# Linear attention and gated FFN on one core: another order of the K steps, rounding by 1,024 columns

**Profile.** How to read it: one execution, slowest core, us unless ns; L and a number is a source line. 1 busy time by engine, 2 the same in 40 slices (tenths; PEclk the granted TensorE clock), 3 DMA queues, 4 the chain that set the end, 5 groups by cost and what they waited for, 6 DMA issues and landing times.

```text
span 465.2 us, 5797 instructions
## 1 busy us (share of the span) xinstructions
PE 433.8 (93%) x2070; PEld 199.7 (43%) x2078; DVE 257.8 (55%) x435; ACT 205.3 (44%) x386; POOL 176.1 (38%) x206
## 2 busy tenths in 40 slices
PE   2879888699998999999999999999999999999995
PEld 1334334244454444444444444444444444444442
DVE  5887788877789797946345401343640134355116
ACT  4655765553677755944235341014435111353410
POOL 2598898777553333706200072120006413000400
PEclk9989999799999999999999999999999999999999
DMA  7952017022022222021400000140000005000002
GB/s 249 332 203 55 24 50 243 2 92 90 1 92 91 92 91 84 8 90 53 130 1 0 0 1 0 35 147 1 0 2 0 0 1 182 1 0 0 1 0 90
DMA packets 15436, 29.48 MB, mean 63 GB/s; under 512 B 1712, under 2 KB 1712, under 8 KB 15408
## 3 DMA queue, kind: packets, MB, share of 16 engines
q1 hardware_dynamic: 15408, 29.12, 19.1%
HBM read 24.92 MB, written 4.19 MB: 63 GB/s over the span
## 4 chain that ended last, share of the span: by engine, by line
PE 79%; DVE 8%; ACT 6%; issue 4%; POOL 2%; DMA 1%; SPq 0%; DVEq 0%; ACTq 0%; POOLq 0%
PE ring_b L1117 32%; PE ring_a L1117 29%; PE ring_b L1187 8%; PE ring_b L1186 8%; DVE msum L818 2%; DVE work L834 1%; DMA raw<-w_qk_t 1%; DVE bn L705 1%; ACT fu L578 1%; ACT yy L547 1%; ACT xt_lo L528 1%; ACT xt_hi L527 1%; DVE wg L826 1%; DVE wu L826 1%; ACT wd L563 1%
## 5 line engine op out<-in xcount | busy, mean ns | idle before, releaser
L610 ACT ACTIVATE work<-ring_a,ngs 128x512 f32<-128x512 f32 x48 | 33.0, 687 | 112.5 <-PE ring_a L1117 112.5
L1117 PE MATMUL ring_b<-xt_hi,wu 128*128 128x512 f16 x192 | 72.8, 379 | 0.6 <-DVE wu L826 0.6
L1187 PE MATMUL ring_b<-wd,fu 128*128 128x512 bf16 x192 | 72.8, 379 | 0.4
L1117 PE MATMUL ring_b<-xt_lo,wu 128*128 128x512 f16 x192 | 72.8, 379 | 0.0
L1117 PE MATMUL ring_a<-xt_lo,wg 128*128 128x512 f16 x192 | 72.8, 379 | 0.0
L1117 PE MATMUL ring_a<-xt_hi,wg 128*128 128x512 f16 x192 | 72.8, 379 | 0.0
L1186 PE MATMUL ring_b<-wd,fu 128*128 128x512 bf16 x184 | 69.7, 379 | 0.9 <-ACT wd L563 0.9
L923 DVE TENSOR_TENSOR fu<-work,fu 128x512 f16<-128x512 f32 x36 | 24.9, 692 | 63.8 <-ACT fu L616 63.8
L1117 PE MATMUL ring_b<-fu 128*128 128x512 f16 x192 | 48.1, 404 | 3.4 <-DVE ring_b L860 3.4
L958 DVE TENSOR_TENSOR raw<-ring_b,ds_row 128x512 f32<-128x512 f32 x16 | 10.9, 690 | 70.3 <-PE ring_b L1187 70.2
L466 POOL TENSOR_TENSOR qtmp<-x_in,cosf 128x512 f32<-128x512 f32 x4 | 5.6, 1390 | 97.1 <-ACT x_in L589 97.1
(11 more groups left out here) (132 smaller groups left out, 778.5 us busy)
## 6 DMA issues: line engine op xcount, KB each, us to landing
x_in<-x SPq DMA_DIRECT2D x16, 256.0 KB, 3.2
raw<-x SPq DMA_DIRECT2D x16, 256.0 KB, 2.7
out<-yy SPq DMA_DIRECT2D x16, 256.0 KB, 2.1
raw<-gate_w SPq DMA_DIRECT2D x3, 1024.0 KB, 5.2
raw<-up_w SPq DMA_DIRECT2D x3, 1024.0 KB, 5.3
raw<-down_w SPq DMA_DIRECT2D x3, 1024.0 KB, 5.2
raw<-w_qk_t SPq DMA_DIRECT2D x4, 256.0 KB, 5.2
raw<-w_qk_t SPq DMA_DIRECT2D x1, 1024.0 KB, 6.1
```

The lines of the kernel that those rows point to most:

```text
L610: nc.scalar.activation(silu_g[:, n % 2, :], ring_a[a % NA][:, :], ACT.Silu, scale=ngs[:, i:i + 1])\
L1117: last = pe.matmul(dst, lhs, rhs, start=start and n == 0, stop=stop and n == len(terms) - 1)
L1187: last = pe.matmul(dst[:, :], fu_lo[:, i, c:c + P], wd[:, i, :], start=False, stop=(i == IB - 1))
```

**Starting point.**

| what | value |
| --- | --- |
| time, median of 3 runs (lowest, highest) | 468.47 us (466.18, 468.94) |
| profiled execution: its time, its span | 467.03 us, 465.2 us |
| busy over the span: PE, DVE, ACT, POOL | 433.8, 257.8, 205.3, 176.1 us |
| 16 to 60 us: busy PE, DVE, ACT, POOL of 44 us; granted clock | 39.46, 35.30, 25.81, 38.08; 0.96 |
| 60 to 100 us: the same, of 40 us | 32.73, 32.44, 22.86, 31.26; 0.91 |
| 100 to 140 us: the same, of 40 us | 40.00, 30.23, 23.50, 27.45; 1.00 |
| VectorE, one first rounding operation of 128x512 (`msum`) | 886 ns mean |
| VectorE, one `weight_low` block | 890 ns mean |
| VectorE, one low half of x (`xn_low`) | 880 ns mean, 16 to 170 us |
| GpSimd, epsilon addition (`veps`), 128x1 | 356 ns mean |

**Reference program.**

```python
def _L0_attn_ref(X, W_in, b_in, W_out, b_out):
    ...
    QKV = jnp.einsum('bsd,ed->bse', X, W_in) + b_in
    Q, K, V = jnp.split(QKV, 3, axis=-1)
    rot_dim = D // 2
    Q = rope(Q, rot_dim)
    K = rope(K, rot_dim)
    A = jnp.sum(feature_map(K) * V, axis=-2)      # feature_map: x / max(norm(x), 1e-12)
    Y = A[:, None, :] * Q
    Y = jnp.einsum('bsd,ed->bse', Y, W_out) + b_out
    return Y + X

def _quantized_matmul(x, w, scale):
    wq = w.astype(jnp.float8_e4m3fn).astype(x.dtype)
    y = jnp.einsum('bsi,io->bso', x, wq)
    return y * scale

def _L0_ffn_ref(...):                             # 512 -> 1536 -> 512
    gate = jax.nn.silu(_quantized_matmul(x, gate_w, gate_scale))
    up = _quantized_matmul(x, up_w, up_scale)
    fuse = gate * up
    return _quantized_matmul(fuse, down_w, down_scale)

x = L0_attn_X
xn = _layernorm(x, axis=-1)
s = _L0_attn_ref(xn, ...)
g = _silu(_L0_ffn_ref(xn, ...))
x = x + s * g
```

**Patch.** In a K step ACT makes the high half of K tile t-1 at the head of its list instead of after the transposes. VectorE takes that tile's low half ahead of its sum, and adds epsilon itself. GpSimd makes the low half of x for one tile in four instead of one in two. A pair of weight blocks is rounded by operations of 1,024 columns in place of two of 512. The tables of how many blocks are squared and rounded in which step are new (in K steps 4 to 11 six blocks instead of eight, two more in step 15), and the query weights' halves are made one block a step, the low ones in steps 12 to 15 instead of two each in 12 and 13.

```diff
-ROUND_K = [0] * 4 + [1] * 8 + [0] * 4
-ROUND_POST = [5]
-ROUND_GU = [2, 2, 2] + [1] * 9
-ROUND_Q = [1] * KC
+ROUND_K = [0] * 4 + [2, 0, 2, 0, 2, 0, 0, 0, 0, 0, 0, 2]
+ROUND_POST = [4]
+ROUND_GU = [2, 2, 2, 2, 0, 2, 2, 0, 2, 0, 0, 2]
+ROUND_Q = [0, 2, 0, 2]
...
-UP_K = [0] * 3 + [1] * 8 + [0] * 4 + [1]
-UP_POST = [2, 1, 1, 2]
-UP_GU = [2, 2] + [1] * 10
+UP_K = [0] * 2 + [1] * 8 + [0] * 5 + [1]
+UP_POST = [2, 2, 1, 1]
+UP_GU = [2, 2, 1, 1, 2, 1, 1, 1, 0, 1, 0, 1]
...
-UP_END = [3]
+UP_END = [4]
...
         def low_by_pool(t):
 
-            return t >= TPC and t % 2 == 1
+            return t >= TPC and t % 4 == 1
...
             def rsqrt_var(t):
                 pool.wait_ge(stats_ready, t + 1)
-                n = done(pool.tensor_scalar(veps[:, t:t + 1], mv[:, t, 1:2], LN_EPS, 1.0, ALU.add, ALU.mult))
-                pool.wait_ge(pool_done, n)
...
                 pool.tensor_tensor(k[:, 0, :], rot[:, 0, 0, :], rot[:, 1, 1, :], ALU.subtract).then_inc(k_rotated, 1)
-                pool.tensor_tensor(k[:, 1, :], rot[:, 0, 1, :], rot[:, 1, 0, :], ALU.add).then_inc(k_rotated, 1)
                 pool.wait_ge(pool_done, m)
                 pool.tensor_scalar(krn[:, t:t + 1], krn[:, t:t + 1], 1e12, KHAT_UP, ALU.min, ALU.mult)\
                     .then_inc(krn_ready, 1)
+                pool.tensor_tensor(k[:, 1, :], rot[:, 0, 1, :], rot[:, 1, 0, :], ALU.add).then_inc(k_rotated, 1)
...
             for t in range(NT):
+                if t:
+                    k_high(t - 1)
                 if t + LAG < NT:
                     xn_high(t + LAG)
                 square_k(t)
                 if t + 2 < NT:
                     evacuate_turned(t + 2)
-                if t:
-                    k_high(t - 1)
                 scale_up(blocks_of(UP, t))
                 if 5 <= t < 5 + KC:
                     sum_squares("q", t - 5)
-                if t in (11, 12):
-                    weight_high("q", 2 * (t - 11), 2 * (t - 10))
+                if 11 <= t < 11 + KC:
+                    weight_high("q", t - 11, t - 10)
...
-                dve.bn_aggr(mv[:, t, :], bn6[:, t % 2, :]).then_inc(stats_ready, 1)
+                then(dve.bn_aggr(mv[:, t, :], bn6[:, t % 2, :]))
+                dve.tensor_scalar(veps[:, t:t + 1], mv[:, t, 1:2], LN_EPS, None, ALU.add).then_inc(stats_ready, 1)
...
+                n = blocks.start
+                while n < blocks.stop:
+                    width = 2 if n % 2 == 0 and n + 1 < blocks.stop else 1
+                    key, k, end = QUANT[n // KC], n % KC, n + width
+                    big = magic[:, n % NMAGIC:n % NMAGIC + width, :]
+                    added = msum[:, n % 2:n % 2 + width, :]
+                    wait_raw(dve, key, k)
+                    dve.wait_ge(scaled_up, end)
+                    if n:
+                        dve.wait_ge(rounded, n)
+                    then(dve.scalar_tensor_tensor(added, big, MAGIC_MIN, raw_of(key)[:, k:k + width, :], ALU.max,
+                                                  ALU.add))
+                    if key[0] in "gu":
+                        dve.wait_ge(squares_ready, end)
+                    dve.scalar_tensor_tensor(quantised(key, k, width), big, MAGIC_MIN, added, ALU.max, ALU.subtract)\
+                        .then_inc(rounded, width)
+                    n = end
...
             for t in range(NT):
                 if t == TPB + LAG:
-                    take_gram(0)
+                    take_gram(0, 0, 2)
                 if t + TPC < NT:
                     statistics(t + TPC)
                 if t + LAG < NT:
                     normalise(t + LAG)
+                if t == TPB + LAG:
+                    take_gram(0, 2, KC)
                 take_k(t)
                 if t:
+                    k_low(t - 1)
                     add_k(t - 1)
                 if t + LAG < NT and not low_by_pool(t + LAG):
                     xn_low(t + LAG)
-                if t:
-                    k_low(t - 1)
                 quantise(blocks_of(ROUND, t))
-                if t == 4:
+                if t == 5:
                     row_scales()
                 if t == 9:
                     add_squares("q")
-                if t == 11:
+                if t == 10:
                     piece_scale("q")
+                if t == 12:
                     q_bound()
                     add_squares("f0")
-                if t in (12, 13):
-                    weight_low("q", 2 * (t - 12), 2 * (t - 11))
-                if t == 13:
+                if 12 <= t < 12 + KC:
+                    weight_low("q", t - 12, t - 11)
+                if t == 14:
                     ffn_scale(0)
```

More of the change, by code:

```diff
@@ L800, in ffn_scale, with quantised @@
                     .then_inc(ffn_scale_ready, 1)
-            def quantised(key, k):
+            def quantised(key, k, width):
                 kind, n = key
                 if kind == "d":
-                    return wd[:, n * KC + k, :]
-                return (wg if kind == "g" else wu)[:, k, n * D:(n + 1) * D]
+                    return wd[:, n * KC + k:n * KC + k + width, :]
+                return (wg if kind == "g" else wu)[:, k:k + width, n * D:(n + 1) * D]
             def quantise(blocks):
[L810 to L827, removed]
@@ L852, in k_low, with take_gram @@
                                          k_hl[:, t % NKH, 0, :], ALU.mult, ALU.subtract).then_inc(k_lo_ready, 1)
-            def take_gram(b):
-                if b == 0:
+            def take_gram(b, m0, m1):
+                if b == 0 and m0 == 0:
                     dve.wait_ge(wv_landed, 16)
-                for m in range(KC):
+                for m in range(m0, m1):
                     dve.wait_ge(gram_full, KC * ((b + 1) * TPB - 1) + m + 1)
@@ L1014, in _ @@
                     add_squares("q")
-                if t == 11:
+                if t == 10:
                     piece_scale("q")
+                if t == 12:
                     q_bound()
                     add_squares("f0")
-                if t in (12, 13):
-                    weight_low("q", 2 * (t - 12), 2 * (t - 11))
-                if t == 13:
+                if 12 <= t < 12 + KC:
+                    weight_low("q", t - 12, t - 11)
+                if t == 14:
                     ffn_scale(0)
+            k_low(NT - 1)
             add_k(NT - 1)
-            k_low(NT - 1)
             quantise(blocks_of(ROUND, NT))
-            take_gram(1)
+            take_gram(1, 0, KC)
             dve.scalar_tensor_tensor(shift[:, :], mv[:, :, 0], -1.0, rstd[:, :], ALU.mult, ALU.mult)\
@@ L1216, in _ @@
                     sum_partitions("q")
-                if t == 12:
+                if t == 13:
                     sum_partitions("f0")
```

**Outcome.** The kernel now needs 0.61% more time.

The changed kernel takes 470.78 us (median of 6 runs, 469.66 to 472.08) against 468.36 us for the kernel before on the same chip. The ratio is 1.0061, with a 95% interval of 1.0039 to 1.0084: slightly slower, where 462 us had been forecast.

What follows compares the result with a forecast made beforehand. Until about 88 us a loop between VectorE and ScalarE, not TensorE, was taken to bound the K steps. Terms 8 + 1 + 1.5 - 3.3 gave about 7 us less: 462 us, range 456.5 to 467.5.

Steps and rivals of the forecast that it cites:

- some 10 us from the K steps: K steps: 8 us from steps 4 to 10, about 1 from steps 0 to 3, 1.5 from the second batch's first Gram product.
- The wait at the first query: Step 15: first query product waits for the query weights' last low half, 5.8 us less 2.6 hidden; loss 3.3 us.
- worst case: VectorE keeps its 6.9 us pace, first query wait grows to 5 us with slower clock: 471 us; chance of slower 0.06.
- Most of the wait for the high half goes: K steps: VectorE's wait for ScalarE's high half, 11.7 us in nine steps; most of 1.3 us a step should go.
- VectorE's work falls to near 5.7 us a step, and TensorE becomes the bound: Steps 4 to 10: VectorE no longer sets the pace, giving about 1.2 us a step, 8 us in all.
- About 1 us from steps 0 to 3: K steps 0 to 3, ahead of the main stretch: a gain of about 1 us.
- 1 to 2 us from the first Gram product of the second batch: That product takes 5.10 us after a wait instead of 2.59; a gain of 1 to 2 us there.

**Why the forecast was wrong: the K steps gave 3 us instead of 10, and one weight half cost 6.8 us instead of 3.3.**

**Main cause of the measured outcome.** The forecast was 462 us (456.5 to 467.5; its terms, added up exactly, give 461.3). It counted on some 10 us from the K steps, and they brought TensorE 3.00: the Gram product ahead of the first query product began at 109.14 us instead of 112.14. More than that was lost right behind it. The query product could have begun at 111.73 us (114.73 in the kernel before), but it began at 116.14, 4.41 us late, of which the profile shows 4.25 as idle time: VectorE had to make the last low half of the query weights, which the change had queued behind a rounded pair of weight blocks in step 15. Behind that idle time the clock was granted at 0.51, and the product took 4.98 us instead of 2.59. That is 4.41 + 2.39 = 6.80 us lost against 3.00 us won: 3.8 us, and everything later passed it on, as forecast: the span is 3.7 us longer (468.9 against 465.2). With that half made one step sooner, and nothing else altered, the changed kernel took 464.79 us, 0.9935 of the kernel before.

**The wait at the first query: right in mechanism, too small by half.** The forecast had 3.3 us: a list of VectorE of 5.8 us from taking K tile 15 to the end of the weight half, less the Gram product of 2.6 us beside it (3.2 us exactly). The list took 6.4 us (109.70 to 116.08), since the sum and the rounding were stretched, and it began 0.56 us behind the start of that Gram product. More important, the slower clock behind an idle TensorE was left out of the sum, though the trace before showed it: the Gram product of tile 8 took 5.10 us behind a 3.39 us wait, and such a product takes 2.59 us at the full clock. The forecast had it only in its worst case.

**"Most of the wait for the high half goes": right.** It fell from 11.7 us to 2.7 us (30 to 90 us).

**"VectorE's work falls to near 5.7 us a step, and TensorE becomes the bound": the step that failed.** The forecast took the operations at the length they had before, and had no term for longer ones. Between K tiles 4 and 11 the seven steps went from 52.60 us (38.31 to 90.91) to 49.49 us (39.33 to 88.82), 3.1 us instead of 8. VectorE's busy time did not fall from 41.92 us but rose to 47.12, 6.7 us a step. Rounding became cheaper (10.6 us for seven blocks, 8.3 us for six), and the low half of K was no longer stretched (7.2 to 5.4 us). But the seven sums of K went from 4.9 to 9.1 us, five low halves of x cost 5.5 us where three had cost 3.1, and epsilon added 1.1 us. The rest is the scale of the query weights, computed a step sooner and so inside this stretch (its five small operations took 1.6 us).

The sums did not become more work: they now begin when GpSimd is already busy. In the kernel before, a sum stood right behind taking K and began 0.2 to 0.3 us ahead of GpSimd's next large operation, the rotation's first multiplication or a low half of x. The sum kept its 0.74 us, and it was GpSimd's operation that took long: 1.52 us for the low half below, which took 1.16 us at its shortest in the changed kernel.

```profile
68.20 0.74 DVE L846 SCALAR_TENSOR_TENSOR k_sum<-work,krn,k_sum 128x512 f32<-128x512 f32 x1
68.43 1.52 POOL L430 TENSOR_TENSOR fu<-x_in,fu 128x512 f16<-128x512 f32 x1
```

In the changed kernel the low half of K has that place. The sum stands behind it, and all of the seven began while GpSimd's operation was running:

```profile
67.73 1.10 POOL L441 TENSOR_TENSOR work<-work,table_or_y 128x256 f32<-128x256 f32 x1 [0.39 <-DVE work L832]
68.16 1.22 DVE L844 SCALAR_TENSOR_TENSOR k_sum<-work,krn,k_sum 128x512 f32<-128x512 f32 x1
```

Both engines pay. GpSimd's two multiplications of K by the rotation tables went from 0.93 and 0.85 us to 1.07 and 1.15 us each, while the last addition of its rotation, beside which VectorE used to round a block, fell from 0.90 to 0.50 us: the collision moved, and grew on VectorE's side. With the new order alone in the kernel before, the sums took 1.51 us each instead of 0.74, VectorE's busy time rose by 7 us, and the kernel took 467.06 us, 0.9986 of before. With the rotation cut to 8 of 128 feature pairs in the changed kernel, the same VectorE work shrank by 6.6 us and the seven steps by 7.5 us, and the kernel took 456.15 us. VectorE was then busy 5.8 us a step and TensorE throughout (41.34 of 41.99 us): with most of the overlap gone, the failed step holds. So part of the old wait had only held apart two engines that get in each other's way, and removing it bought little.

The Trainium skill, in "SBUF — State Buffer", section "Who interferes with whom", says: "A DVE instruction with two SBUF inputs contends with a GpSimd instruction that reads SBUF". One with at most one SBUF input, it says, does not, outside some fast modes. The traces agree where they can be held against it: the sum of K reads two such tiles and took from 0.74 up to 1.67 us depending on what GpSimd did, while taking K, from PSUM and one such tile, took 0.74 to 0.75 us in all five kernels. The first sum of a batch reads one tile only and still went from 0.48 to 0.95 us; no run here shows whether that is such a fast mode.

**The worst case came true, for another reason.** The forecast named 471 us as its strongest way to the other side and left it out of the range: VectorE staying at 6.9 us a step, and a wait of 5 us with a slower clock at the first query. The kernel took 470.78 us, with 7.07 us a step and a wait of 4.25 us. But the low halves of x, which were to hold the pace, are 2.4 of the 5.2 us that VectorE's busy time grew by; the sums are 4.2, against savings elsewhere. No run put the low halves back on GpSimd.

**"About 1 us from steps 0 to 3": wrong in sign.** K tile 4 was taken at 39.33 us instead of 38.31; half of that delay was there at K tile 0 (19.01 instead of 18.52). VectorE waited about as long as before in these steps, now for the high half in steps 1 and 3 (1.59 and 1.82 us), where it stands early in its list, and the sums took 0.94 to 1.64 us instead of 0.49 to 0.73.

**"1 to 2 us from the first Gram product of the second batch": too small.** TensorE was ready for it at 84.6 us before and 84.8 us after, so the steps up to there had brought TensorE nothing: it had lost some 5 us at 62 to 70 us, to a late low half of x and the slower clock behind it. But VectorE came to the first batch's Gram sums 2.7 us sooner (84.44 instead of 87.10) and now reads them in two halves. TensorE waited 0.52 + 1.58 us instead of 3.39, and the clock held: the product ended at about 89.7 instead of 93.1 us. In TensorE's time all of the gain of the K steps is at this one product.

**What to carry to other kernels.**

Before a wait is taken out, ask what the other engine does in that time: VectorE's sum of K had one length when it began ahead of GpSimd's operation and another when it began behind it, and durations from a trace hold only for that overlap. A small job that gates a product (here the last weight half) belongs ahead of a job that gates nothing yet, however evenly another order spreads the work. An idle TensorE costs its wait and can cost, behind it, a stretch at the lower clock, so a sum of waits needs both terms.

**What was not expected of the hardware.**

A slow VectorE operation is not a fixed price: between K tiles 4 and 11 the sum of K averaged 0.74 us in the kernel before, 1.36 us in the changed one, 1.51 us with the order alone, and 1.05 us with a short rotation. Which of the two engines pays depended on who began first: the sum kept 0.74 us when it began ahead of GpSimd's operation, and took 1.65 to 1.67 us when it began while GpSimd was making a low half of x.

A wait of 0.52 and one of 1.58 us in front of halves of one Gram product left the granted clock up (six matmuls in 1.46 and in 1.47 us), while 3.39 and 4.25 us were followed by products of 5.10 and 4.98 us. The 3.25 us in front of the transposes at 65 us was followed by a granted clock of 0.60 (65.95 to 70.23 us), and with the short rotation 2.72 us in front of the first query product by one of 0.50 (103.09 to 106.00 us).
